# GpSimd's first unit: products and low part of a tile's x ahead of its mean and root

**Trace summary.** The page is one execution under the profiler, slowest core; times in us unless marked ns, Lnnn a source line. Parts: engine busy times, 40 slices in busy tenths (PEclk is TensorE's granted clock), DMA queues, the critical chain, the costliest instruction groups (busy, mean ns, idle before and its releaser), DMA issues.

```text
span 427.5 us, 7667 instructions
## 1 busy us (share of the span) xinstructions
PE 421.1 (99%) x2081; PEld 337.6 (79%) x2081; DVE 280.4 (66%) x539; ACT 186.4 (44%) x334; POOL 179.9 (42%) x323
## 2 busy tenths in 40 slices
PE   7999999999999999999999999999999999999997
PEld 5688888888887888887888888888878888878786
DVE  4987567556577566576565675565675665765676
ACT  5753444443444444444434444434444434444441
POOL 1564435435345344354344354353453353553520
PEclk9999999999999999999999999999999999999999
DMA  8434443334444334434244433343443344342324
GB/s 281 147 80 115 100 118 103 75 97 123 98 105 115 71 100 106 115 98 107 74 114 98 120 100 77 94 123 98 108 113 73 98 111 109 98 108 75 87 51 124
DMA packets 82024, 45.01 MB, mean 105 GB/s; under 512 B 68256, under 2 KB 68704, under 8 KB 81888
## 3 DMA queue, kind: packets, MB, share of 16 engines
q1 hardware_dynamic: 81584, 44.33, 39.8%
q10 hardware_dynamic: 432, 0.59, 0.4%
HBM read 20.00 MB, written 8.39 MB: 66 GB/s over the span
## 4 chain that ended last, share of the span: by engine, by line
PE 94%; DMA 1%; DVE 1%; SPq 1%; POOL 1%; issue 1%; ACT 0%; DVEq 0%; POOLq 0%
PE p_gate L678 41%; PE p_val L678 41%; PE p_y L698 12%; DMA up_raw<-up_w_t 1%; SPq L219 1%; DVE y_sb L500 0%; PE p_val L650 0%; POOL a_hi L311 0%; POOL scaled L308 0%; PE p_gate L650 0%; DVE q_rounded L526 0%; DVE h L547 0%; PE p_gate L657 0%; POOL a_lo L315 0%; DVE last_max L509 0%
## 5 line engine op out<-in xcount | busy, mean ns | idle before, releaser
L547 DVE SCALAR_TENSOR_TENSOR h<-p_val,rstd,gelu 128x512 f32<-128x512 f32 x128 | 95.3, 746 | 129.9 <-PE p_val L678 129.5
L389 ACT ACTIVATE gelu<-p_gate,rstd 128x512 f32<-128x512 f32 x128 | 87.5, 684 | 149.1 <-PE p_gate L678 139.4
L304 POOL TENSOR_TENSOR mean_sq_eps<-mean_sq,rms_eps 128x1 f32<-128x1 f32 x64 | 12.2, 190 | 224.3 <-PE p_val L678 210.3
L361 ACT ACTIVATE q<-q_rounded 128x1024 bf16<-128x1024 f32 x63 | 66.7, 1058 | 78.2 <-DVE q_rounded L582 78.2
L678 PE MATMUL p_gate<-up_hi,a_lo 128*128 128x512 f32 x248 | 80.6, 406 | 0.6 <-POOL a_lo L315 0.6
L678 PE MATMUL p_val<-up_hi,a_hi 128*128 128x512 f32 x248 | 78.2, 396 | 0.0
L678 PE MATMUL p_val<-up_hi,a_lo 128*128 128x512 f32 x248 | 78.1, 396 | 0.0
L678 PE MATMUL p_val<-up_lo,a_hi 128*128 128x512 f32 x248 | 78.1, 396 | 0.0
L678 PE MATMUL p_gate<-up_lo,a_hi 128*128 128x512 f32 x248 | 78.1, 395 | 0.0
L678 PE MATMUL p_gate<-up_hi,a_hi 128*128 128x512 f32 x248 | 78.1, 395 | 0.0
L568 DVE TENSOR_REDUCE h_max<-h 128x1 f32<-128x1024 f32 x63 | 76.6, 1216 | 1.2
(11 more groups left out here) (74 smaller groups left out, 247.1 us busy)
## 6 DMA issues: line engine op xcount, KB each, us to landing
xt_in<-x_t SPq DMA_DIRECT2D x32, 256.0 KB, 2.8
x_all<-x SPq DMA_DIRECT2D x32, 256.0 KB, 2.9
out<-y_sb SPq DMA_DIRECT2D x31, 256.0 KB, 2.0
up_raw<-up_w_t SPq DMA_DIRECT2D x6, 256.0 KB, 5.4
down_raw<-down_w_t SPq DMA_DIRECT2D x1, 1024.0 KB, 8.0
q_t<-q SPq DMA_TRANSPOSE x63, 3.1
up_raw<-up_w_t ACTq DMA_DIRECT2D x2, 256.0 KB, 3.1
out<-y_sb SPq DMA_DIRECT2D x1, 128.0 KB, 2.0
```

The source lines that it names most:

```text
L304: pool.tensor_tensor(mean_sq_eps[:, j:j + 1], mean_sq[:, j:j + 1], rms_eps[:, :], ALU.add).then_inc(pool_step, 1)
L361: act.activation(q[j % 2][:, :], q_rounded[j % 2][:, :], ACT.Copy, bias=-ROUND).then_inc(q_ready, 1)
L389: act.activation(gelu[c][:, :], p_gate[c][:, :], ACT.Gelu, scale=rstd[:, j:j + 1]).then_inc(gelu_done, 1)
L547: nc.vector.scalar_tensor_tensor(h[s][:, c * W:(c + 1) * W], p_val[c][:, :], rstd[:, j:j + 1], gelu[c][:, :], op0=ALU.mult, op1=ALU.mult). ...
```

**Timings so far.**

| what | value |
|---|---|
| device time, median of 3 runs | 429.4 us (429.03 to 429.54) |
| device time of the profiled execution | 429.27 us |
| its span in the profile | 427.5 us |
| PE busy | 421.1 us, 99% of the span |
| DVE busy | 280.4 us, 66% |
| ACT busy | 186.4 us, 44% |
| POOL busy | 179.9 us, 42% |
| PE waiting for `a_lo` | 0.6 us, once |

**Reference program.**

```python
scale = cond @ norm_w.T + 1.0
ms = jnp.mean(x * x, axis=-1, keepdims=True)
h = x * (scale[:, None, :] * jax.lax.rsqrt(ms + EPS))
u = h @ up_w.T
val, gate = jnp.split(u, 2, axis=-1)
h = val * jax.nn.gelu(gate, approximate=False)
hq = act_quant(h)        # rows scaled to integers of -128..127 and back
wq = weight_quant(down_w)  # -1, 0, 1 times one scale
y = hq @ wq.T + x
```

**Change tried.** In the first unit's tiles 2 and 3, GpSimd makes `scaled`, `a_hi` and `a_lo` first, and then `mean_sq_eps` and `rstd`. Before, `mean_sq_eps` stood ahead of the products. Tiles 0 and 1 and all later units are as they were. The numbers in the waits follow the new order of the steps.

```diff
                 if by_others:
                     mean()
 
                     pool.wait_ge(pool_step, BEFORE - 1 + j)
+                elif first:
+                    product()
+
+                    pool.wait_ge(pool_step, step + 2)
+                    low_part()
+                    mean()
+
+                    pool.wait_ge(pool_step, step + 3)
                 else:
                     mean()
                     product()
 
                     pool.wait_ge(pool_step, step + 3)
                     low_part()
                 pool.tensor_tensor(rstd[:, j:j + 1], mean_sq_eps[:, j:j + 1], minus_half[:, :],
                                    ALU.pow).then_inc(rstd_ready, 1)
```

**Effect.** The kernel needs nearly the same time, 0.2% less.

| what | before | after |
|---|---|---|
| device time, median of 19 runs each | 429.43 us (429.03 to 429.79) | 428.55 us (428.21 to 429.15) |
| span in the profile | 427.5 us | 426.4 us |
| PE waiting for `a_lo` | 0.6 us, once | none |

The ratio of after to before is 0.998, with a 95% interval of 0.9974 to 0.9986: the kernel became 0.88 us faster. The two spans differ by 1.1 us, but not all of that is the change. Ahead of it, in tile 0's last chunk, TensorE came out of its last wait for the weights' `up_hi` at 11.73 us in the trace of before and at 11.55 us in that of after. That is 0.18 us of start-up, and it shifts all later rows; 0.92 us are left.

What follows compares the result with a forecast made beforehand. TensorE, busy for 99% of the span, was taken as the bound. Removing its stop of 0.65 + 0.26 = 0.91 us gave 429.4 - 0.9 = 428.5 us, range 428.1 to 429.1 us.

Steps and rivals of the forecast that it cites:

- The size: Ahead of tile 2: TensorE's stop costs 0.65 us idle plus 0.26 us slower restart, 0.91 us together, all removed.
- the restart: Tile 2's first six gate matmuls take 1.66 us behind the stop, the later six 1.40 us: 0.26 us.
- The time of `a_lo`: GpSimd at tile 2: `a_lo` ends at about 16.1 us, over 3 us before TensorE wants it at about 19.3 us.
- That the gain lasts: After tile 2: nothing is added to TensorE and later units follow its pace, so the gain should reach the end.
- The margin at tile 3: VectorE reads tile 2's val until 26.04 us, TensorE's tile 3 val starts at 26.24 us; up to 0.1 us lost.
- The way to the other side: Tile 3's products delay VectorE's down-weights pass; val of tile 3 waits 1.0 us: 429.5 us, no gain.

**Why the prediction was right.**

**The main cause.** The kernel was 0.88 us faster (429.43 to 428.55 us) because TensorE no longer stops ahead of tile 2 for `a_lo`, which GpSimd made late: it stood 2.27 us for tile 2's squares, which `a_lo` doesn't need. With only tile 2's part of the change the kernel took 428.57 us; with the old order but nothing for tile 2's mean to wait for, 428.72 us; with tile 2's products held back until TensorE had finished tile 1, 433.98 us. VectorE's shorter second pass over the down weights (1.22 us, before 1.67 us) is not the cause: it was as short (1.22 us) in the kernel that lost time, and with an extra VectorE instruction that put VectorE later than before, the kernel still took 428.79 us.

The prediction named the wait, and that holds. It did not say why the wait cost so much: the two products behind it took 1.16 and 1.62 us beside VectorE's passes, where undisturbed ones take 0.62 us. At 0.62 us each, by an estimate from the rows, `a_lo` would have ended at 18.46 us and not at 20.00 us, in time for TensorE's weight loads, which stood idle for it from 18.97 us. So by this estimate the wait did its harm by moving the products beside VectorE; no run has the one without the other.

**The size.** The prediction took 0.65 us of idle time and 0.26 us by which the first gate behind it was longer than the others, 0.91 us in all. The trace after has neither, and 0.92 us are left of the spans' difference when start-up is taken out. Reading the idle time alone would have given about 0.7 of it; the restart was the rest. As the trace has it, the restart has two parts: three pairs of matmuls in a row take 1.40 us, 0.47 us each, while one lasts 0.63 us, so that each runs 0.16 us into the next and a stop loses this once; and the first pair behind the stop took 0.73 us, 0.10 us more. The prediction gave a gain beyond 0.2% and one within it about the same chance. Measured are 0.20%, by the interval 0.14 to 0.26%, so on which side the gain lies stays open.

**The time of `a_lo`.** It was worked out as 16.1 us from tile 3's undisturbed products; it ended at 15.98 us in a trace that runs 0.18 us ahead. That is 2.86 us before the weight load that takes it, and not over 3 us: the prediction counted to the matmul, which starts 0.23 us behind its weight load. Moving the mean and the root behind it cost nothing: the root was ready at 17.36 us, and gelu of tile 2 started at 20.72 us, just behind its gate, which was done at 20.63 us.

**That the gain lasts.** TensorE is busy for 99% of the span both before and after, and no later wait stops it. Counted from the end of tile 1's products to the end of the span, the kernel before takes 408.1 us and the kernel after 407.2 us. With tile 2's products held back, 4.93 us lost at tile 2 were 4.9 us lost at the end.

**The margin at tile 3.** The prediction kept VectorE where it was and allowed up to 0.1 us of loss ahead of tile 3's val. Here the reasoning was incomplete, and luck helped. The prediction measured the margin to the matmul, 26.04 us against 26.24 us. But it is the weight load that waits for VectorE, and before the change that load started at 26.92 us, which becomes 26.01 us: with VectorE where it was, nothing of the margin would have been left. What kept it open is that VectorE came earlier. Its pass over the down weights took 1.22 us and not 1.67 us, `h` of tile 2's first chunk ended at about 25.42 us (half of the pair's 1.40 us behind 24.72 us), and the weights for tile 3's val were loaded at 25.84 us, without a wait. With an extra VectorE instruction of 0.81 us this margin was used up: the load waited 0.45 us for `h`, and the six matmuls behind it took 0.26 us longer. What the loss would be with VectorE exactly where it was, no run shows.

**The way to the other side.** It was feared that GpSimd's products of tile 3 would hold up VectorE's pass. They met, but the other way round: the pass began at 19.24 us and took 1.22 us, and GpSimd's `scaled`, begun at 19.31 us, took 1.62 us instead of 0.62 us. GpSimd had that time to spare: tile 3's `a_lo` ended at 22.32 us, and TensorE started tile 3 at about 24.83 us.

**What to carry to other kernels.**

When an engine that bounds the kernel stops once, look at what the instruction it waits for was itself waiting for: work that doesn't need an input should not stand behind the wait for that input in an engine's fixed order. Look also at what runs beside the delayed work: here two products took more than twice as long because the wait had moved them beside another engine's passes. Size the stop by its idle time and by how much longer the first work behind it takes than the same work elsewhere. Then follow the next buffer that the earlier engine will want, since that margin shrinks by what was gained, and measure it to the instruction that waits, which can be a weight load and not the matmul.

**What the runs showed of the hardware.**

A stop of 0.65 us left the granted clock at 1.00 in the kernel before, the 2.4 GHz level. A stop of 3.12 us (with tile 2's products held back) was followed by a granted clock of 0.52 for 2.9 us, so mostly the 1.2 GHz level, and of 0.81 for the next 1.7 us, and the twelve matmuls behind the stop took 1.49 + 0.32 = 1.81 us longer than usual. Of these, 0.26 us is what the restart cost behind the stop of 0.65 us; the other 1.55 us are an estimate of what the clock cost. It did not always come: of the four executions of that kernel three had a mean clock of 0.992 to 0.996 and took 433.69 to 434.39 us, and one had 1.0 and took 432.68 us. The Trainium skill ("TensorE: Matmul & The Clock Gate", What's actually happening) says that the clock has these two states and that idleness brings the lower one. This trace agrees, with 1.00 ahead of the stop and 0.52 behind it.

VectorE and GpSimd slowed each other down in some of their meetings. GpSimd's `scaled` took 0.61 us beside VectorE's reduction (tile 3 in the kernel before) and 1.62 us when it began 0.07 us behind VectorE's pass of 128x2048 float32; that pass took 1.22 us then, but 1.67 us in the kernel before, where GpSimd's `a_lo` had begun 0.14 us ahead of it and took 0.73 us, as elsewhere. In these two meetings the one that began first kept its usual duration. It is no rule: in the kernel after, GpSimd's root of tile 3 began at 22.55 us, 0.24 us ahead of VectorE's `q_rounded`, and took 1.03 us instead of 0.55 us, while `q_rounded` took its usual 0.75 us. The Trainium skill ("GPSIMD Engine Reference", Specifications) says that GpSimd shares its interfaces to SBUF with VectorE and names contention with VectorE's instructions in two-port modes or with two inputs in SBUF. The 1.62 us and 1.67 us agree with that if the pass, which has one tensor as its input, ran in such a mode; no run here shows which mode it was in.
